# Attention softmax: one exponential over all eight heads, with the maximum's subtraction and the row sums on VectorE

## The diff under test

VectorE adds the negated maximum to all 1024 columns right after it has found it. ScalarE then takes one exponential of 1024 columns, behind `aoT` and `sig_e`, without bias and without accumulator. VectorE adds up the 128 probabilities of each head just ahead of the reciprocal. Two semaphores order the new steps.

```diff
--- before.py
+++ after.py
@@ -1770,6 +1770,8 @@
             s_ps = count("s_ps", 1)
             masked = count("masked", 1)
             s_ready = count("s_ready", 1)
+            max_step = count("max_step", 1)
+            sum_step = count("sum_step", 1)
             exp_ready = count("exp_ready", 1)
             prec_ready = count("prec_ready", 1)
             probs_ready = count("probs_ready", 2)
@@ -1964,11 +1966,9 @@
                     a = nc.scalar
                     act.wait_ge(w_in, 16 * 9)
 
-                    def exponentials(s, side, heads):
-                        for h in heads:
-                            last = a.activation(probs[:, side, h], probs[:, side, h], ACT.Exp, bias=neg_max[:, h:h + 1],
-                                                accum_out=psum[:, h:h + 1])
-                        return last
+                    def exponentials(s, side):
+                        act.wait_ge(s_ready.sem, s_ready.at(s, 1))
+                        return a.activation(probs[:, side], probs[:, side], ACT.Exp)
 
                     def turn(s, parity):
                         if has(s, 0):
@@ -1980,9 +1980,6 @@
                             part = slice(here[0], here[-1] + 1)
                             act.wait_ge(both_ps.sem, both_ps.at(s + 2, 1))
                             a.activation(bothT[:, part], ps[:, BOTH, D * here[0]:D * here[-1] + D], ACT.Copy).then_inc(both_sb.sem, 1)
-                        if has(s, 1):
-                            act.wait_ge(s_ready.sem, s_ready.at(s + 1, 1))
-                            exponentials(s + 1, 1 - parity, range(2))
                         if has(s, 0):
                             act.wait_ge(pv_ps.sem, pv_ps.at(s, 1))
                             a.activation(aoT[:], ps[:, OUT, 0:D], ACT.Copy).then_inc(aoT_sb.sem, 1)
@@ -1990,7 +1987,7 @@
                             act.wait_ge(sel_ps.sem, sel_ps.at(s - 1, 1))
                             a.activation(sig_e[:], ps[:, 3, D:D + E1], ACT.Exp, scale=-1.0).then_inc(sig_ready.sem, 1)
                         if has(s, 1):
-                            exponentials(s + 1, 1 - parity, range(2, H)).then_inc(exp_ready.sem, 1)
+                            exponentials(s + 1, 1 - parity).then_inc(exp_ready.sem, 1)
                         if has(s, 2):
                             act.wait_ge(qk_ps.sem, qk_ps.at(s + 2, 1))
                             for n in range(2):
@@ -2069,7 +2066,9 @@
                                                           SCALE, c["adj_off"][:].unsqueeze(1).to_broadcast([P, 2, P]), ALU.mult, ALU.add)
                         last.then_inc(masked.sem, 1)
                         dve.wait_ge(masked.sem, masked.at(s, 1))
-                        v.tensor_reduce(neg_max[:], probs[:, side], AX.X, ALU.max, negate=True).then_inc(s_ready.sem, 1)
+                        v.tensor_reduce(neg_max[:], probs[:, side], AX.X, ALU.max, negate=True).then_inc(max_step.sem, 1)
+                        dve.wait_ge(max_step.sem, max_step.at(s, 1))
+                        v.tensor_tensor(probs[:, side], probs[:, side], neg_max[:].unsqueeze(2).to_broadcast([P, H, P]), ALU.add).then_inc(s_ready.sem, 1)
 
                     def add_bias(s, side):
                         dve.wait_ge(v_ps.sem, v_ps.at(s, 1))
@@ -2102,8 +2101,10 @@
                         hold(dve)
                         v.tensor_tensor(row(s), ps[:, OUT, D:2 * D], row(s), ALU.add).then_inc(out_added.sem, 1)
 
-                    def reciprocals(s):
+                    def reciprocals(s, parity):
                         dve.wait_ge(exp_ready.sem, exp_ready.at(s, 1))
+                        v.tensor_reduce(psum[:], probs[:, 1 - parity], AX.X, ALU.add).then_inc(sum_step.sem, 1)
+                        dve.wait_ge(sum_step.sem, sum_step.at(s, 1))
                         v.reciprocal(prec[:], psum[:]).then_inc(prec_ready.sem, 1)
 
                     def layernorms(s, parity):
@@ -2129,7 +2130,7 @@
                         part = slice(min(n for n, _, _ in both), max(n for n, _, _ in both) + 1)
                         v.tensor_scalar(var[:, part], mv[:, part, 1], LN_EPS, None, ALU.add).then_inc(var_ready.sem, 1)
                         if has(s, 1):
-                            reciprocals(s + 1)
+                            reciprocals(s + 1, parity)
                         dve.wait_ge(rstd_ready.sem, rstd_ready.at(s + 3, 1))
                         if has(s, 0) and has(s, -2):
```

## What the kernel has to compute

```python
q, k, v = h @ Wq + bq, h @ Wk + bk, h @ Wv + bv          # h: layernorm of x, 64 x 128 x 256
s = einsum("bqhd,bkhd->bhqk", q, k) / sqrt(32)
s = where(adj, s, masked)
p = softmax(s, axis=-1)        # exp(s - max) / sum, for each head and query
x = x + einsum("bhqk,bkhd->bqhd", p, v) @ Wo + bo
```

## Baseline

| | |
|---|---|
| Time, median of 3 runs | 5471.95 us (5471.78 to 5472.57) |
| Profiled execution, and its span | 5474.54 us, 5472.8 us |
| Attention stage: window 4260 to 5050 us, busy | DVE 593.0, PE 546.3, ACT 411.1, POOL 353.2 us |
| One turn, from one reciprocal (L2107) to the next, 4602.51 to 4614.44 us | 11.93 us |
| The eight exponentials (L1969), mean of one, with 191 ns for each read of the accumulator | 393 ns |
| `d_x3n` layernorm (L2139), mean | 1125 ns |

### One profiled run, no edit

One profiled execution on the slowest core, in us unless ns is written; L12 is line 12 of the kernel. 1 busy time (PEld: TensorE's weight loads), 2 busy tenths in 40 slices (PEclk: granted clock), 3 DMA queues, 4 the chain that ended last, 5 costly groups with the idle time before them and its releaser, 6 DMA issues. The chain is left out here.

```text
span 5472.8 us, 188019 instructions
## 1 busy us (share of the span) xinstructions
PE 3773.4 (69%) x74096; PEld 2764.7 (51%) x74097; DVE 3025.1 (55%) x8689; ACT 1592.1 (29%) x4413; POOL 1871.8 (34%) x1890
## 2 busy tenths in 40 slices
PE   7888888888888111117877877877877566776860
PEld 4565656565656111115555555555554455554750
DVE  5565656656565799963333333333333577777543
ACT  3343434343434000111111111111111455554210
POOL 2232323232323799961111111111111344444027
PEclk8898989898989555557788788788787899998985
DMA  2333333333333211124444444444443211111555
GB/s 81 121 102 122 103 121 103 120 104 119 105 118 105 82 36 62 62 69 119 125 125 125 125 125 125 125 126 125 121 125 95 60 46 41 44 45 35 177 164 150
DMA packets 686518, 559.01 MB, mean 102 GB/s; under 512 B 231681, under 2 KB 587137, under 8 KB 686465
## 3 DMA queue, kind: packets, MB, share of 16 engines
q1 hardware_dynamic: 674176, 524.76, 32.4%
q0 software_dynamic: 12288, 33.57, 1.9%
HBM read 295.47 MB, written 262.67 MB: 102 GB/s over the span
## 5 line engine op out<-in xcount | busy, mean ns | idle before, releaser
L534 PE MATMUL a_ps<-a_wqkvg,a_x1nT 128*128 128x512 f32 x1024 | 544.4, 693 | 0.0
L1566 POOL TENSOR_TENSOR c_rms<-c_ms,minus_half 128x8 f32<-128x8 f32 x64 | 104.8, 1637 | 1271.4 <-DVE c_ms L1616 1271.4
L1503 ACT ACTIVATE c_uu<-c_ps 128x128 f32<-128x128 f32 x512 | 141.3, 276 | 1028.0 <-PE c_ps L1349 1028.0
L694 POOL TENSOR_TENSOR a_rnorm<-a_ss,minus_half 128x16 f32<-128x16 f32 x64 | 185.6, 2900 | 647.5 <-DVE a_ss L859 647.5
L534 PEld LDWEIGHTS a_ps<-a_wqkvg,a_x1nT 128*128 128x128 f32 x1024 | 225.1, 226 | 269.4 <-issue 269.4
L1342 PE MATMUL c_ps<-c_uu,c_k_mix 32*32 32x64 f32 x12288 | 231.4, 262 | 105.6 <-ACT c_uu L1503 103.7
L965 DVE TENSOR_TENSOR b_prod_d<-b_a_sys,b_x_sys 128x93 f32<-128x93 f32 (+15 forms) x248 | 297.9, 1201 | 10.2 <-DVE b_x_sys L966 2.1
L1032 PE MATMUL b_ps_back<-ident,b_x_sys 128*128 128x128 f32 x256 | 50.6, 374 | 346.2 <-POOL b_x_sys L1083 343.7
L1342 PEld LDWEIGHTS c_ps<-c_uu,c_k_mix 32*32 32x32 f32 x12288 | 162.2, 127 | 189.2 <-issue 189.2
L687 POOL TENSOR_TENSOR a_rstd<-a_var,minus_half 128x2 f32<-128x2 f32 x64 | 44.7, 698 | 590.7 <-DVE a_var L744 590.7
L635 ACT ACTIVATE a_tanh<-a_ps 128x512 f32<-128x512 f32 x256 | 152.1, 595 | 316.0 <-PE a_ps L534 316.0
(11 more groups left out here) (348 smaller groups left out, 9845.9 us busy)
## 6 DMA issues: line engine op xcount, KB each, us to landing
scratch_kqT<-a_kqT SPq DMA_DIRECT2D x128, 512.0 KB
c_kqT<-scratch_kqT SPq DMA_DIRECT2D x128, 512.0 KB, 3.9
scratch_vs<-a_vs SPq DMA_DIRECT2D x64, 512.0 KB
c_vs<-scratch_vs SPq DMA_DIRECT2D x128, 256.0 KB, 3.8
c_far<-scratch_reach SPq DMA_DIRECT2D x256, 96.0 KB, 2.6
e_tile_x<-scratch_sorted_x SPq DMA_DIRECT2D x160, 128.0 KB, 2.1
scratch_sorted_y<-e_tile_y SPq DMA_DIRECT2D x40, 512.0 KB, 3.0
scratch_gate<-a_gate SPq DMA_DIRECT2D x64, 256.0 KB
```

The source lines that it names most:

```text
L534: last = mm(ps[:, u, bank], x1nT[:, u, k], wqkvg[:, n, k], start=k == 0, stop=k == 1)
L694: chain.done(g.tensor_tensor(rnorm[:, u], ss[:, u], c["minus_half"][:, 0:2 * H], ALU.pow))
L1503: a.activation(uu[:, t, block_cols(k)].rearrange("p (g d) -> p g d", d=DK), solved[:, k], ACT.Copy).then_inc(uu_ready.sem, 1)
L1566: g.tensor_tensor(rms[:], ms[:], c["minus_half"][:, 0:H], ALU.pow).then_inc(rms_ready.sem, 1)
```

## On the chip

New time over old: 1.0171, so slower.

The changed kernel took 5565.78 us (median of 4, 5561.78 to 5572.56) against 5472.26 us for the kernel before: a ratio of 1.0171 (95% interval 1.0153 to 1.0189), 93.5 us slower. The forecast was 5506 us, in a range of 5466 to 5540 us. One later execution of the kernel before took 7470.7 us, in a slower state, and is left out of every comparison.

A forecast was written before the change was run, and what follows sets the result against it. VectorE was taken to bound attention: new passes of 2.55 us less waits of 1.8 us gave +0.75 us; port terms -0.55 and +0.35 made +0.55 us a turn, +34 us over 62 turns, hence 5506 us, range 5466 to 5540.

The forecast's parts named there:

- what bounds: Attention stage: VectorE sets the pace, busy 593 us of the window; ScalarE's shorter work pays only where VectorE waits for it.
- the bare sum: VectorE, attention: summing the exponentials is a reduce like the one finding the maximum, 1.22 us a turn.
- the subtraction without a neighbour: VectorE, attention: subtracting the maximum over 1024 columns, scaled from 957 ns for 768 columns, takes 1.22 us.
- The three waits: VectorE's waits for rstd 0.91 us, the values' projection 0.59 us and sig_e 0.31 us all go, together 1.8 us.
- the short layernorm passes: VectorE, after the reciprocal: xn runs short ahead of GpSimd, x3n waits only for the division's first half; -0.55 us.
- the forecast's other side: xn and x3n both run ahead of the division, about 0.4 us each; turn 0.5 us shorter, kernel about 5440 us.
- the subtraction's stretching: VectorE, attention: GpSimd's residual addition beside the subtraction may stretch it, +0.35 us a turn.

## Afterwards

### Why the prediction was wrong

**The main cause of the 93.5 us.** VectorE sets the turn of the attention stage, and the change gave it 3.35 us more a turn, against waits of 1.7 us that it covered. The terms, measured between 4400 and 5000 us: the sum of the exponentials 1.21 us, the subtraction of the maximum 1.70 us, xn (the layernorm pass of attention's next input) 1.28 in place of 0.956 us, `sig_d` (a small step of the routing) 0.30 in place of 0.18 us. Covered: the wait for rstd 0.91 us, for `sig_e` 0.31 us, and 0.50 of 0.59 us for the values' projection. Net 1.6 us in the steady turns, 1.51 us over all of them. VectorE waited 4 us for TensorE in those 600 us, and none for ScalarE. With TensorE's clock lifted from 0.79 to about 0.9 by idle products the changed kernel took 5568.1 us, the same; the loss is VectorE's own. With the sum alone moved to VectorE the kernel took 5534.5 us, with the subtraction alone 5525.1 us.

**Right: what bounds, and the bare sum.** That VectorE sets the pace and ScalarE's relief pays only through VectorE's waits held. The sum, forecast at 1.22 us, was measured at 1.21 us, and the subtraction without a neighbour at 1.225 us. That second figure fits better than its derivation: 957 ns for 768 columns, scaled in proportion to 1024, give 1.28 us and not the 1.22 us that the forecast wrote. The three waits went as forecast, but for 0.09 us.

**The step that failed: the short layernorm passes, -0.55 us.** The argument was that xn, ready at the reciprocal's end, would run ahead of GpSimd's division of the probabilities, so that xn would be short and only x3n (the layernorm pass ahead of the experts) would wait, for the division's first half. In the loop xn did start first, by 0.09 to 0.10 us, and in all 58 such turns it was still held to the end of the first half, and x3n to the end of the second: xn and x3n together took 2.41 us, where 2.08 us stood before and 1.53 us was forecast. That is 0.88 us a turn, 55 us over 62 turns, of a miss of 60 us. The terms below add to it on paper, but durations overlap at their ends. By starts, which don't, the stretch with the sum and these two passes grew by 0.65 us (3.03 to 3.68 us) where the forecast's terms come to about -0.2, and the stretch with the subtraction by 0.89 us (2.73 to 3.62 us) where they come to about +0.7: 0.8 and 0.2 us, against a miss of 0.96 us a turn. Who goes first was not to be told from the order of release. In an early turn of the same trace, ahead of the loop, xn led by 0.16 us and was short:

```profile
4289.44 0.38 DVE L2140 TENSOR_SCALAR d_xn<-d_x,d_mv,d_rstd 128x256 f32<-128x256 f32 x1
4289.60 2.16 POOL L2027 TENSOR_TENSOR d_probs<-d_probs,d_prec 128x512 f32<-128x512 f32 x2 [0.65 <-DVE d_prec L2108]
4289.73 1.13 DVE L2140 TENSOR_SCALAR d_x3n<-e_acc,d_mv,d_rstd 128x256 f32<-128x256 f32 x1
```

With xn put ahead of the reciprocal both passes ran ahead of the division and took 0.40 and 0.36 us; that shows the hold-up to be the division's. From the sum's start to the first instruction behind the two passes VectorE then needed 1.84 us in place of 3.68 us; 0.87 us of the gain went back to two small instructions that now met the division, and the rest, in the turns with TensorE at a low clock, to the wait for the values' projection: the kernel took 5548.2 us. With TensorE's clock kept up as well it took 5518.6 us. So the forecast's other side, that both passes running ahead would bring the kernel to about 5440 us, missed too: it counted the 1.3 us given back, but not that the division would hold up the next instructions, and its 0.5 us left out the forecast's own 0.35 us for the stretched subtraction (with it the turn is 0.2 us shorter, about 5460 us). The Trainium skill, SBUF — State Buffer, section "Who interferes with whom", says that a VectorE instruction in a two-port mode (tensor_scalar can be one) and a GpSimd instruction exclude each other, and that the one to issue first keeps the ports for the whole instruction. The trace agrees that xn waits for the end of a GpSimd instruction; which one counts as first is not read off the recorded starts, as 0.10 us of lead lost and 0.16 us won.

**Undersized: the subtraction's stretching.** It was put at 0.35 us and was 0.48 us: with the residual addition moved away the subtraction took 1.225 us for 1.70, the addition 0.72 for 1.76 us, and `sig_d`, which had run until the end of that addition, 0.17 for 0.30 us; the forecast had not counted those 0.12 us. By the same section of the Trainium skill, SBUF — State Buffer, a VectorE instruction with two SBUF inputs contends with a GpSimd instruction that reads SBUF, and the order of issue decides which of two is held up. The trace agrees that the two contend. It does not agree that the order of their starts decides: the subtraction started 0.53 us ahead and still grew by 0.48 us, along with the addition.

**Not foreseen: a second limit 1 us behind.** It hardly touched the change's own time (VectorE's 4 us of waiting in 600), but it decided what the repairs were worth. The change spreads the same work of TensorE over a longer stage, and its clock in the stage fell from 0.90 to 0.79, a mean of the levels of 2.4 and 1.2 GHz; six idle products more a turn brought it back to about 0.9. At the low level the values' projection takes 2.05 us in place of 1.11 us and ends later. With xn put ahead of the reciprocal the turns of the loop with a mean clock of 0.85 or more took 12.5 to 12.9 us, and those with 0.64 to 0.75 took 13.4 to 14.0 us. The limit does not lie at one length of turn: with the subtraction alone the turns took 12.8 to 13.1 us at a clock of 0.80 over 600 us, and VectorE waited only 4.0 us for TensorE in them. That this comes from where in the turn VectorE's work stands is likely but not shown. The Trainium skill, TensorE: Matmul & The Clock Gate, section "HAM oscillation — how this bites in real kernels", describes a clock that goes to and fro because the engine's work comes with gaps; the trace agrees that it goes to and fro, with 0.50 and 1.00 within one turn of the changed kernel, and with 0.86, 0.85, 0.64 and 0.75 in four turns in a row with xn ahead.

### What to carry to other kernels

Before work is moved to the engine that sets the turn, add up its full price there: the pass, and what the pass meets on a shared port; set against it only the waits of that engine. A gain that hangs on one engine starting a tenth of a microsecond ahead of another is not to be counted; give it a place in the order where the lead is certain. And once the limiting engine's turn gets shorter, look for the next limit, here TensorE at its low clock, before the gain is booked.

### What the runs showed of the hardware that was not expected

- A two-input addition of 1024 columns on VectorE (1.22 us alone) and one of 256 columns on GpSimd (0.72 us alone), the second starting 0.53 us after the first, took 1.70 and 1.76 us: both were stretched, and the earlier one did not keep its length. In one early turn of the same trace the second started 0.86 us after the first, and they took 1.22 and 0.94 us: only the later one was stretched. Descriptor work of an indirect DMA on GpSimd in the same place did not stretch the VectorE addition (1.22 us).
- A start 0.10 us ahead of GpSimd's division left VectorE's layernorm pass behind it (1.28 us, in 58 of 58 turns); starts 0.16 to 0.17 us ahead put it in front (0.36 to 0.38 us).
- Six products of 128 columns a turn, placed in TensorE's idle time, raised its granted clock in the stage from 0.79 to about 0.9 and cost the kernel nothing that could be measured. They paid 30 us only where VectorE had been waiting for TensorE.
- One exponential of 1024 columns took ScalarE 1.06 us; eight of 128 columns with bias and accumulator had taken 8 x 0.393 = 3.14 us. ScalarE saved 2 us a turn, and none of it reached the end.
